# A mixture of experts on one core: the upper product written with the inner features on the partitions

### What does this kernel compute?

```python
B, T, E, C, H, G = (2, 512, 8, 256, 512, 16)
idx = jnp.argmax(gates, axis=1)
h = jnp.einsum('nc,ech->neh', x, W1) + b1[None]
h = jnp.take_along_axis(h, idx[:, None, None], axis=1)[:, 0, :]
h = jax.nn.gelu(h, approximate=False)
o = jnp.einsum('nh,ehc->nec', h, W2) + b2[None]
o = jnp.take_along_axis(o, idx[:, None, None], axis=1)[:, 0, :]
o = o * scores[:, None]
```

### Which lines change?

The upper product's operands change places: the expert's weights become the stationary operand in blocks of 128 inner features, the turned tokens the moving one, so the inner features come out on the partitions. Gelu writes the lower product's operand directly; the activation's transposes and the copy behind them are gone. ScalarE copies the expert's upper weights of each tile into a fixed buffer, two tiles ahead. The bias of the upper product is held by inner feature on the partitions, laid out so on the host, and added along the columns by a broadcast.

```diff
-        b1 = sb("b1", [P, E_, HM])
+        b1 = sb("b1", [P, E_, HM // P])
...
-                    act.dma_start(b1[:].rearrange("p e n -> p (e n)"), d["moe_b1"].rearrange("e n -> (e n)").unsqueeze(0)
-                                  .broadcast_to([P, E_ * HM])).then_inc(w_loaded, 16)
+                    act.dma_start(b1[:].rearrange("p e m -> p (e m)"), d["moe_b1"]).then_inc(w_loaded, 16)
...
-                    def go_up(n, j, e):
+                    def go_up(n, j):
+                        pe.wait_ge(w_copied, n + 1)
                         pe.wait_ge(hsT_ready, n + 4)
                         pe.wait_ge(up_free, n + 1)
-                        for k in range(KD):
-                            last = pe.matmul(up[:, j % 2, :], hsT[:, j % 2, k, :], w1[:, bass.ds(e, 1), k, :],
-                                             start=(k == 0), stop=(k == KD - 1))
+                        for m in range(HM // P):
+                            for k in range(KD):
+                                last = pe.matmul(up[:, j % 2, m, :], w_up[:, j % 2, k, m * P:(m + 1) * P],
+                                                 hsT[:, j % 2, k, :], start=(k == 0), stop=(k == KD - 1))
                         last.then_inc(up_ready, 1)
...
                         e = expert_of(n)
-                        e_next = expert_of(n + 1) if not isinstance(n, int) or n + 1 < NT else None
-                        pe.wait_ge(a_ready, n + 1)
-                        for m in range(HM // P):
-                            last = pe.transpose(ap[:, j % 2, m * P:(m + 1) * P], a[:, j % 2, m * P:(m + 1) * P], c.ident[:])
-                        last.then_inc(ap_ready, 1)
                         if not isinstance(n, int) or n + 2 < NT:
                             turn_h(n + 2, turn + (2 + j) // RING, j + 2)
-                        if e_next is not None:
-                            go_up(n + 1, j + 1, e_next)
-                        pe.wait_ge(aT_ready, n + 1)
+                        if not isinstance(n, int) or n + 1 < NT:
+                            go_up(n + 1, j + 1)
+                        pe.wait_ge(a_ready, n + 1)
...
+                    def take_w(n, j, used):
+
+                        e = act.value_load(expert[0:1, bass.ds(n, 1)], min_val=0, max_val=E_ - 1)
+                        if used is not None:
+                            act.wait_ge(up_ready, used)
+                        act.copy(w_up[:, j % 2].rearrange("p k n -> p (k n)"), w1[:, bass.ds(e, 1), :, :].rearrange(
+                            "p o k n -> p (o k n)")).then_inc(w_copied, 1)
+
                     def gelu(n, j):
                         act.wait_ge(up_free, n + 3)
-                        act.activation(a[:, j % 2, :], a[:, j % 2, :], ACT.Gelu).then_inc(a_ready, 1)
+                        act.activation(aT[:, j % 2], a[:, j % 2], ACT.Gelu).then_inc(a_ready, 1)
 
                     def do_tile(n, turn, j):
-                        act.wait_ge(ap_ready, n + 1)
-                        act.copy(aT[:, j % 2].rearrange("p m n -> p (m n)"), ap[:, j % 2, :]).then_inc(aT_ready, 1)
                         if not isinstance(n, int) or n + 2 < NT:
                             turned(n + 2, j)
+                        if not isinstance(n, int) or n + 2 < NT:
+                            take_w(n + 2, j, n + 1)
                         if not isinstance(n, int) or n + 1 < NT:
                             gelu(n + 1, j + 1)
...
-                        dve.tensor_tensor(a[:, j % 2, :], up[:, j % 2, :], b1[:, bass.ds(e, 1), :].rearrange(
-                            "p o n -> p (o n)"), ALU.add).then_inc(up_free, 1)
+                        dve.tensor_tensor(a[:, j % 2], up[:, j % 2], b1[:, bass.ds(e, 1), :].rearrange(
+                            "p o m -> p (o m)").unsqueeze(2).broadcast_to([P, HM // P, P]), ALU.add).then_inc(up_free, 1)
```

More of the change, by code:

```diff
@@ L2095, in moe @@
             hsT = sb2("hsT", [P, 2, KD, P])
-            a = sb2("a", [P, 2, HM])
+            a = sb2("a", [P, 2, HM // P, P])
+            w_up = sb2("w_up", [P, 2, KD, HM])
             aT = sb2("aT", [P, 2, HM // P, P])
@@ L2100, in moe @@
             tp = c.ps("tp2", [P, 2, 512], ctx=st)
-            up = c.ps("up", [P, 2, HM], ctx=st)
-            ap = c.ps("ap", [P, 2, 512], ctx=st)
+            up = c.ps("up", [P, 2, HM // P, P], ctx=st)
             dn = c.ps("dn", [P, 2, 512], ctx=st)
@@ L2106, in moe @@
             tp_ready, hsT_ready, up_ready, up_free = sem("tp2"), sem("hsT"), sem("up"), sem("up_free")
+            w_copied = sem("w_copied")
             ys_free, summed, gated = sem("ys_free"), sem("summed"), sem("gated")
-            a_ready, ap_ready, aT_ready, dn_ready, ys_ready = sem("a"), sem("ap"), sem("aT"), sem("dn"), sem("ys")
+            a_ready, dn_ready, ys_ready = sem("a"), sem("dn"), sem("ys")
             def tiles(eng, do_tile):
@@ L2188, in _ @@
                     turn_h(1, 0, 1)
-                    go_up(0, 0, expert_of(0))
+                    go_up(0, 0)
                     tiles(pe, do_tile)
@@ L2198, in turned @@
                         act.copy(hsT[:, j % 2].rearrange("p k n -> p (k n)"), tp[:, j % 2, 0:DM]).then_inc(hsT_ready, 1)
+                    def take_w(n, j, used):
[4 more added lines that the diff above has]
+                            "p o k n -> p (o k n)")).then_inc(w_copied, 1)
                     def gelu(n, j):
                         act.wait_ge(up_free, n + 3)
-                        act.activation(a[:, j % 2, :], a[:, j % 2, :], ACT.Gelu).then_inc(a_ready, 1)
+                        act.activation(aT[:, j % 2], a[:, j % 2], ACT.Gelu).then_inc(a_ready, 1)
                     def do_tile(n, turn, j):
-                        act.wait_ge(ap_ready, n + 1)
-                        act.copy(aT[:, j % 2].rearrange("p m n -> p (m n)"), ap[:, j % 2, :]).then_inc(aT_ready, 1)
                         if not isinstance(n, int) or n + 2 < NT:
                             turned(n + 2, j)
+                        if not isinstance(n, int) or n + 2 < NT:
+                            take_w(n + 2, j, n + 1)
                         if not isinstance(n, int) or n + 1 < NT:
                             gelu(n + 1, j + 1)
+                    act.wait_ge(w_loaded, 16 * (2 * E_ + 2))
+                    take_w(0, 0, None)
                     turned(0, 0)
+                    take_w(1, 1, None)
                     turned(1, 1)
@@ L2301, in lay_out @@
     a["w_redT"], a["wgT"] = g[f1 + "w_red"].T, g[f1 + "wg"].T
-    a["moe_w1"], a["moe_w2"], a["moe_b1"], a["moe_b2"] = (g[f1 + n] for n in ("W1", "W2", "b1", "b2"))
+    a["moe_w1"], a["moe_w2"], a["moe_b2"] = (g[f1 + n] for n in ("W1", "W2", "b2"))
+    a["moe_b1"] = g[f1 + "b1"].reshape(-1, P).T
     p = np.arange(P)[:, None]
```

### What did one profiled run look like?

One profiled execution on the slowest core, in us unless ns is written; L12 is line 12 of the kernel. 1 busy time (PEld: TensorE's weight loads), 2 busy tenths in 40 slices (PEclk: granted clock), 3 DMA queues, 4 the chain that ended last, 5 costly groups with the idle time before them and its releaser, 6 DMA issues. The chain is left out here.

```text
span 1338.6 us, 23715 instructions
## 1 busy us (share of the span) xinstructions
PE 1074.4 (80%) x9343; PEld 887.3 (66%) x9344; DVE 825.8 (62%) x1468; ACT 648.3 (48%) x1094; POOL 382.1 (29%) x319
## 2 busy tenths in 40 slices
PE   6969996997965778756999577775689957599996
PEld 5658886997962466645898247664579857366664
DVE  6786645657468559955554855995555475344443
ACT  6555514425323447862563244787265345333332
POOL 1000002013033339940000332995000030144442
PEclk9989997998987888997899788899889955699999
DMA  8040002000000000002000000000100098534431
GB/s 272 1 133 1 1 0 98 2 1 1 1 1 0 0 21 27 23 2 67 0 1 1 1 0 17 28 26 2 63 6 1 1 335 288 171 110 123 123 125 34
DMA packets 45659, 70.50 MB, mean 53 GB/s; under 512 B 5666, under 2 KB 37171, under 8 KB 45301
## 3 DMA queue, kind: packets, MB, share of 16 engines
q1 hardware_dynamic: 39224, 45.39, 10.1%
q0 software_dynamic: 4992, 19.54, 4.7%
q10 hardware_dynamic: 1344, 4.19, 0.8%
HBM read 48.10 MB, written 17.73 MB: 49 GB/s over the span
## 5 line engine op out<-in xcount | busy, mean ns | idle before, releaser
L1151 ACT COPY at_area<-at_work 128x512 f32<-128x512 f32 (+1 forms) x136 | 91.1, 708 | 94.8 <-PE at_work L1259 40.2
L52 DVE TENSOR_TENSOR ml_rT<-ml_r_in,ml_rT 128x512 fp32r<-128x512 f32 x64 | 44.2, 690 | 89.7 <-ACT ml_r_in L1573 89.5
L1572 ACT ACTIVATE ml_rT<-ml_f,cols 128x512 fp32r<-128x512 f32 x64 | 44.3, 692 | 85.2 <-PE ml_f L47 85.2
L2183 PEld LDWEIGHTS moe_dn<-moe_w,moe_aT 128*128 128x128 f32 x312 | 59.3, 190 | 25.1 <-issue 19.1
L2164 PE MATMUL moe_up<-moe_w,moe_hsT 128*128 x156 | 74.7, 602 | 0.4 <-issue 0.4
L2183 PE MATMUL moe_dn<-moe_w,moe_aT 128*128 x312 | 73.8, 380 | 0.8 <-ACT moe_aT L2206 0.8
L1299 PE MATMUL at_work<-at_Kbd,at_area 32*32 32x128 f32 x2048 | 49.7, 303 | 29.4 <-DVE at_T L1436 27.1
L1259 PE MATMUL at_work<-w_qk,at_area 128*128 128x512 f32 x128 | 64.6, 663 | 9.6 <-ACT at_area L1147 9.6
L45 PE MATMUL ml_f<-ml_w,ml_rT 128*128 128x256 f32 x256 | 71.8, 281 | 0.0
L46 PE MATMUL ml_f<-ml_w,ml_rT 128*128 128x256 f32 x256 | 71.2, 278 | 0.0
L47 PE MATMUL ml_f<-ml_w,ml_rT 128*128 128x256 f32 x256 | 71.1, 278 | 0.0
(11 more groups left out here) (321 smaller groups left out, 3347.5 us busy)
## 6 DMA issues: line engine op xcount, KB each, us to landing
moe_w<-in_moe_w SPq DMA_DIRECT2D x16, 512.0 KB, 10.6
row_dram<-X SPq DMA_DIRECT2D x16, 512.0 KB, 5.1
at_Kbd<-at_area SPq DMA_DIRECT2D x128, 32.0 KB, 1.8
ml_w_in<-in_w SPq DMA_DIRECT2D x4, 1024.0 KB, 6.3
row_dram<-moe_hrow SPq DMA_DIRECT2D x8, 512.0 KB, 7.7
X<-in_x SPq DMA_DIRECT2D x6, 512.0 KB, 9.6
rows<-mod_rows_dram SPq DMA_DIRECT2D x1, 3072.0 KB, 11.4
w_ffn<-in_w_ffn SPq DMA_DIRECT2D x1, 2048.0 KB, 15.8
```

The costliest lines, as they stand in the source:

```text
L1151: return act.copy(out, in_)
L1572: act.activation(rT[:, n % RING, 0, :], f1[:, n % 2, :], ACT.Relu, bias=c.cols[:, col:col + 1])
L2183: last = pe.matmul(dn[:, j % 2, 0:DM], aT[:, j % 2, m, :], w2[:, bass.ds(e, 1), m, :], start=(m == 0), stop=(m == HM // P - 1))
```

### What were the times without the change?

| what | value |
|---|---|
| median of 3 runs | 1339.77 us (1339.1 to 1345.51) |
| the profiled execution's own time, and its span | 1340.57 us, 1338.6 us |
| first block of the experts, TensorE's granted clock in 1085 to 1125 us | 0.50 |
| tile loop, 1175 to 1320 us: TensorE's granted clock | 1.00 |
| 1260 to 1280 us of it: busy TensorE, VectorE, ScalarE, GpSimd | 20.00, 9.29, 7.26, 9.44 us |
| first transposes of the activation: TensorE idle until Gelu (L2202) is done | 1.56 us |
| last lower product: TensorE idle until the copy (L2206) is done | 0.76 us |
| mean of one load of weights for the upper product (L2164) | 194 ns |

### What was expected?

The prediction took TensorE as the bound, 4.15 us a tile; 18.7 us for the transposes plus about 2 us at the first and last tiles, 21 us off 1339.8 us, gave 1319 us, range 1311 to 1334.

### Did it help?

Faster: a run takes 1.7% less time than it did.

The kernel takes 1319.65 us after the change (median of 4 runs, 1317.61 to 1320.96), against 1339.43 us before (4 runs, 1337.76 to 1345.51) beside it: a ratio of 0.983, with a 95% interval of 0.9807 to 0.9854. So it is 1.7% faster, clear of the spread. The profiled execution took 1318.82 us, its span is 1316.9 us.

What follows compares the result with a forecast made beforehand.

Steps and rivals of the forecast that it cites:

- TensorE bounds the stage: Tile loop: in steady state the chain of waits is TensorE alone, 4.15 us a tile; the other engines' work fits beside it.
- 39 x 0.48 = 18.7 us saved: Tile loop: removing the activation's four transposes saves TensorE 0.48 us in each of 39 tiles, 18.7 us.
- The loads just hide and the product stays near 1.72 us: Upper product: 16 weight loads, estimated 0.107 us each, hide under 128-column passes of 0.107 us, so its time stays near 1.72 us.
- About 2 us more: Loop's ends: about 2 us saved where first-tile transposes wait for Gelu (1.56 us) and the last tile for the copy (0.76 us).
- Up to a few us: Ahead of the loop: the smaller bias load may free up to a few us of transfers.
- The way to the other side: Upper product: f32 loads overlap incompletely, each costing 0.19 us; product 3.0 us, period 5.0, kernel 1372 us; chance of slower 0.14.

### Why was the prediction right?

The main cause is TensorE's time for the four transposes, on an engine that is busy for the whole loop. Of the 22.9 us that the experts' part became shorter, the loop's 37 steady periods give 15.6 us (4.15 us to 3.73 us each). With the four transposes alone put back behind the lower product, where nothing waits for them, the period was 4.17 us again, the loop 16.5 us longer, and the kernel took 1334.7 us, against 1343.1 us for the kernel before in the same series of runs.

Point by point, as the prediction put it:

- "TensorE bounds the stage": right. After the change it is still busy for 20.00 of 20 us, and ScalarE's new copy of the weights, 1.04 us a tile against an estimate of 1.0, is not in the chain of waits.
- "39 x 0.48 = 18.7 us saved" for the transposes: right. They stood in the chain with 0.48 us in each of 37 full periods, with 0.66 us at the first tile and with 0.50 us at the last, 18.9 us in all.
- "The loads just hide and the product stays near 1.72 us": nearly; this is the term that the sum put at nothing. The product rose to 1.79 us, about 2.5 us over the loop, so a tile saves 0.42 us and not 0.48. With the product over half of its columns, 16 loads still took 1.73 us, 0.108 us each, so the loads and not the columns set the lower bound (at half clock, under passes of 8 columns in both cases, two loads of 16 columns were done in 0.12 us and four of 128 columns in 0.93 us), and passes of 128 columns stand at the same pace, 0.112 us each (1.79/16). In the kernel before with the transposes merely left out, where the product keeps its four loads, it took 1.72 us and the period was 3.66 us; so the cutting costs 0.07 us a tile. The pace read from loads at half clock, 0.214 us each, was halved rightly to 0.107. The Trainium skill, page "TensorE: Matmul & The Clock Gate", section "LDWEIGHTS (loading the stationary operand)", gives a load as its columns divided by 1.2, in ns, which makes an estimate of 107 ns for 128 columns. The 0.108 us measured at full clock agree with it; at half clock the same load took 0.214 us, and there the measurement decides.
- "About 2 us more" at the first tile, whose transposes wait for Gelu, and at the last, which waits for the copy: right. The two waits were 1.56 and 0.76 us, and both are gone: add and Gelu of the first tile now run under the second tile's upper product, whose turn comes earlier in TensorE's order. The first tile gave about 0.65 us more that was not foreseen: a gap of 0.37 us ahead of the first upper product is gone, and this product took 2.91 us in place of 3.19. The latter is luck of the execution: in three variants of the changed kernel it took 3.19 to 3.40 us.
- "Up to a few us" for the smaller bias load was named, but was not in the sum: it gave 3.3 us. The bias itself is needed late; what mattered was a load of 0.5 KB for the gate, issued beside the 2 MB broadcast. It landed after 6.0 us before and 1.7 us after; VectorE stood idle for it for 2.65 us before, and not at all after. With the broadcast put back alone the 0.5 KB took 5.6 us, the first block went from 79.1 us back to 82.4 us, and the kernel took 1322.3 us.

So the mechanism was right, and the close hit (1319.65 us for 1319) is partly luck. The sum was 2.5 us too high for the product's slower pace, and about 0.65 and 3.3 us too low for the first tile and the small load; a block that began 1.2 us later in the trace after the change, behind code that had not changed, took most of the difference back. The spans of the two traces differ by 21.7 us, the medians by 19.8 us, where 21 us were forecast.

The way to the other side that the prediction named, loads that cost 0.19 us each in a row and a kernel of 1372 us, did not happen: 0.19 us is how long one load lasts, but the next one starts 0.11 us after it.

### What carries over to other kernels?

Where an engine is busy for a whole loop, each pass taken off it counts in full, even one that no other engine waits for; but price what replaces it, since passes with many loads have the loads' pace as a floor. Read the pace of loads from the starts in a row of them, not from how long one lasts, and check that the passes under them are not shorter than that: at 128 columns of f32 the two are level here, and half the columns would have bought nothing. A load that the change makes smaller may be worth most to its smallest neighbour: look at what waits for the little loads issued beside it.

### What did the runs show of the hardware?

A load of 0.5 KB on one queue landed after 6.0 us when a 2 MB broadcast had been issued 0.4 us earlier on another engine's queue, after 1.7 us when that was 16 KB, and after 5.6 us with the broadcast put back. A load of 16 KB issued 0.01 us ahead of the broadcast, on the queue of the 0.5 KB, landed after 1.8 us. The Trainium skill, page "Trainium Kernel Development and Optimization", section "Key Constraints", says that DMAs issued from different engines' queues run on the same 16 DMA engines and interleave: the two landings agree that a queue of its own did not keep the small load apart.

The loop's start varies with the granted clock. The first upper product took 2.91 to 3.40 us in the traces of the changed kernel and its variants. In one execution the second took 3.31 us in place of 1.79: the clock was still 0.50 (1.2 GHz) in 1165 to 1170 us, where it was 1.00 (2.4 GHz) after the change, though TensorE was busy for all 5 us in both.
